# Query layer of a graph network: both copies of turned rows on ScalarE, and a new order of the layer's work

## The edit

In the query layer, the copy of turned rows from PA into the row tile is taken from VectorE's program and put into ScalarE's, behind the copy from PB that ScalarE already makes. The layer's list of lengths and its lane offsets are replaced: they add up to 572 where they added up to 651, and the lanes lie 115, 114 and 111 apart, with 232 from the last lane to the first one's next pair, where they lay 162, 162, 163 and 164 apart.

```diff
--- before.py
+++ after.py
@@ -65,9 +65,9 @@
            (12, 1, 13, 7, 17, 5, 4, 9, 1, 4, 1, 15, 6, 2, 3, 11, 4, 1, 1, 1, 27, 2, 10, 11, 8, 5,
             14, 2, 23, 9, 4, 3, 1, 8, 1, 10, 5, 8, 2, 11, 4, 4, 5, 10, 20, 3, 14, 17, 5, 6, 7, 2,
             13, 1, 1, 1, 1, 15, 17, 3, 6, 9, 10, 21, 20, 10, 1, 2, 5, 2, 1, 6, 5, 5, 14, 6, 2, 1)),
-    "l2": ((0, 162, 324, 487),
-           (18, 2, 2, 41, 39, 15, 8, 7, 5, 10, 1, 27, 1, 4, 5, 11, 3, 1, 1, 26, 56, 1, 4, 6, 15, 4,
-            19, 10, 10, 1, 15, 57, 2, 21, 6, 1, 1, 2, 1, 13, 1, 9, 97, 13, 21, 21, 1, 9, 7)),
+    "l2": ((0, 115, 229, 340),
+           (20, 3, 8, 19, 6, 27, 4, 12, 4, 21, 5, 13, 11, 4, 18, 22, 2, 1, 13, 4, 19, 6, 1, 11, 21,
+            38, 19, 7, 18, 9, 5, 16, 10, 11, 14, 10, 15, 1, 1, 7, 12, 16, 24, 23, 3, 8, 3, 3, 24)),
     "d3": ((0, 777, 1541, 2404),
            (74, 317, 183, 97, 241, 4, 209, 218, 213, 4, 240, 5, 347, 291, 809, 37)),
     "l3": ((0, 120, 240, 360),
@@ -1258,6 +1258,7 @@
                 if (yield P.place("outT")):
                     a.wait_ge(P.store[l], i * (16 * P.stores) + 16 * P.stores)
                 yield from each(P, i, l, "outT", lambda l: xu_rows(l, 0), lambda l: turned_rows(PB[l]), ACT.Copy)
+                yield from each(P, i, l, "outT", lambda l: xu_rows(l, 1), lambda l: turned_rows(PA[l]), ACT.Copy)
                 yield from sum_of(P, i, l, STATE, 1, SQ, "rowsu")
 
             P2.loop(a, layer2)
@@ -1601,10 +1602,6 @@
                 if (yield P.place("u")):
                     d.wait_ge(late_mask[l], i * (16 * 2) + 16 * 2 * (1 + P0.n(l)))
                 yield from tt(P, i, l, "u", on(SQ), on(Y), lambda l: S[l][3], ALU.mult)
-                if (yield P.place("outT")):
-                    d.wait_ge(P.store[l], i * (16 * P.stores) + 16 * P.stores)
-                    d.wait_ge(P.s[l], P.at(i, l, "outT"))
-                    d.tensor_copy(xu_rows(l, 1), turned_rows(PA[l])).then_inc(P.s[l], 1)
 
             P2.loop(d, layer2)
             handed_on("hold2", "mx2", "den2", "s2")
```

## What the kernel has to compute

```python
edge_index = jnp.stack([src, dst])
...
x = _layernorm(x + _L2_gnn_ref(x, edge_index, edge_attr_16, ...))
...
def _L2_gnn_ref(...):
    q = (x @ Wq + bq).reshape(n, H, DH)
    k = (x @ Wk + bk).reshape(n, H, DH)
    v = (x @ Wv + bv).reshape(n, H, DH)
    e = (edge_attr @ We + be).reshape(-1, H, DH)
    ke = k[src] + e
    ve = v[src] + e
    logits = (q[dst] * ke).sum(-1) / jnp.sqrt(jnp.float32(DH))
    m = jax.ops.segment_max(logits, dst, num_segments=n)
    p = jnp.exp(logits - m[dst])
    denom = jax.ops.segment_sum(p, dst, num_segments=n)
    alpha = p / (denom[dst] + 1e-16)
    out = jax.ops.segment_sum(alpha[:, :, None] * ve, dst, num_segments=n)
    x_r = x @ Wskip + bskip
    g = jax.nn.sigmoid(jnp.concatenate([out, x_r, out - x_r], axis=-1) @ Wbeta)
    out = g * x_r + (1.0 - g) * out
    ...
```

## Where the time went without the edit

| | before |
|---|---|
| median time, 3 runs | 6271.75 us |
| the profiled execution's own time | 6262.08 us |
| span of the profiled execution | 6260.3 us |
| granted TensorE clock, mean | 0.962 of full speed |
| TensorE matmul busy | 5316.3 us (85%) |
| GpSimd busy | 4795.5 us (77%) |
| VectorE busy | 4608.3 us (74%) |
| ScalarE busy | 3716.1 us (59%) |

### Profiler output for the unedited kernel

One profiled execution on the slowest core, in us unless ns is written; L12 is line 12 of the kernel. 1 busy time (PEld: TensorE's weight loads), 2 busy tenths in 40 slices (PEclk: granted clock), 3 DMA queues, 4 the chain that ended last, 5 costly groups with the idle time before them and its releaser, 6 DMA issues.

```text
span 6260.3 us, 83369 instructions
## 1 busy us (share of the span) xinstructions
PE 5316.3 (85%) x14969; PEld 2394.6 (38%) x14969; DVE 4608.3 (74%) x7024; ACT 3716.1 (59%) x6506; POOL 4795.5 (77%) x3808
## 2 busy tenths in 40 slices
PE   3899898886998788888898886888888898788887
PEld 2444444443444333333333332333333343333333
DVE  2666666665676788888888866888888444388886
ACT  1888888886565234443444433444444777688886
POOL 4888888878887888888888828888884788877767
PEclk9999999998999899999999998999999999899999
DMA  2777777778875222222222205555553899965553
GB/s 52 180 185 188 189 189 185 186 181 136 150 149 123 56 47 52 50 50 49 52 49 47 45 17 140 149 154 150 154 152 100 200 217 214 213 130 110 117 117 66
DMA packets 1006547, 780.71 MB, mean 125 GB/s; under 512 B 708339, under 2 KB 913967, under 8 KB 1006394
## 3 DMA queue, kind: packets, MB, share of 16 engines
q1 hardware_dynamic: 816794, 618.16, 41.2%
q0 software_dynamic: 189600, 161.13, 13.4%
HBM read 424.22 MB, written 354.40 MB: 124 GB/s over the span
## 4 chain that ended last, share of the span: by engine, by line
PE 39%; SPq 18%; DVE 15%; issue 13%; ACT 9%; POOL 4%; DMA 2%; DVEq 1%; ACTq 0%; POOLq 0%
PE PA L876 22%; PE PB L876 14%; SPq L474 10%; ACT SQ L1143 5%; SPq L459 3%; SPq L462 3%; DVE XD L1418 2%; DVE Y L1418 2%; DVE H L1418 1%; POOL TILE L723 1%; POOL MAPV L739 1%; DVE MX L1418 1%; DVE H L1444 1%; DMA UN<-MB 1%; PE PA L961 1%
## 5 line engine op out<-in xcount | busy, mean ns | idle before, releaser
L723 POOL DMA_INDIRECT TILE<-T,MAPV x800 | 1112.1, 1390 | 362.3 <-issue 357.8
L1143 ACT ACTIVATE SQ<-SQ 128x500 f32<-128x500 f32 (+2 forms) x1800 | 1096.0, 617 | 206.2 <-DVE SQ L1487 161.6
L1143 ACT ACTIVATE SQ<-PA,VEC 128x500 f32<-128x500 f32 x950 | 638.7, 672 | 474.8 <-PE PA L876 356.8
L842 POOL DMA_INDIRECT out<-ROWS,SCATI x400 | 532.6, 1332 | 207.6 <-issue 118.1
L876 PE MATMUL PA<-SQ,AVG 128*128 128x500 f32 x1200 | 645.9, 626 | 22.9 <-ACT SQ L1143 20.6
L739 POOL DMA_INDIRECT BIG<-T,MAPV x400 | 496.6, 1241 | 202.8 <-issue 202.8
L739 POOL DMA_INDIRECT BIG<-x,DSTI x400 | 503.7, 1259 | 183.2 <-issue 121.3
L739 POOL DMA_INDIRECT MAPV<-MAP,SRCI x400 | 520.9, 1302 | 123.6 <-issue 121.0
L739 POOL DMA_INDIRECT BIG<-x,SRCI x400 | 504.4, 1261 | 121.9 <-issue 121.9
L770 POOL DMA_INDIRECT MAP<-MAPV,SCATI x400 | 498.1, 1245 | 121.9 <-issue 115.2
L1143 ACT ACTIVATE SQ<-PB,VEC 128x500 f32<-128x500 f32 x750 | 499.3, 668 | 104.1 <-PE PB L876 103.7
(11 more groups left out here) (293 smaller groups left out, 11870.9 us busy)
## 6 DMA issues: line engine op xcount, KB each, us to landing
T<-ROWS SPq DMA_DIRECT2D x150, 448.0 KB
MA<-MASKS SPq DMA_DIRECT2D x400, 125.0 KB
T<-ROWS SPq DMA_DIRECT2D x300, 112.0 KB
XD<-xT SPq DMA_DIRECT2D x200, 125.0 KB
XG<-BIG POOLq DMA_DIRECT2D x50, 500.0 KB
XN<-H SPq DMA_DIRECT2D x200, 125.0 KB
UN<-MB SPq DMA_DIRECT2D x200, 125.0 KB
MB<-MASKS SPq DMA_DIRECT2D x200, 125.0 KB
```

The costliest lines, as they stand in the source:

```text
L723: g.indirect_dma_start(tile[l][0:TE, c:c + cols], None, table, bass.IndirectOffsetOnAxis(index(q * J2 + h * J + j), 0)).then_inc(P.got[l], 16)
L842: g.indirect_dma_start(out, bass.IndirectOffsetOnAxis(SCATC(q * J2 + h * J + j), 0), ROWS[l][0:TE, c:c + D], None, bounds_check=N - 1, oob ...
L1143: a.activation(o(l), in_(l), f, **kw).then_inc(P.s[l], 1)
```

## Forecast, written ahead of the run

The prediction took GpSimd's gathers, about 20.5 us a pair, to bound the query layer: 13 us won back by compute plus 2 us of shorter drain, 6271.75 - 15 = about 6257 us, 8 in 10 between 6234 and 6277.

## On the chip

The edit hardly moved the run time (-0.33%).

The changed kernel takes 6246.83 us, the median of 5 runs (6242.96 to 6253.35), against 6271.75 us: the ratio is 0.9967, with a 95% interval of 0.9956 to 0.9977. It is faster, by some 21 to 25 us. The profiled execution took 6242.96 us, its span is 6241.2 us.

A forecast was written before the change was run, and what follows sets the result against it.

The forecast's parts named there:

- The 15: Query layer: total forecast gain in us, 13 from compute catching up with GpSimd's gathers and 2 from a shorter drain.
- VectorE's 0.69 us a pair, 35 us in all if VectorE sets the pace: Query layer: moving the copy frees VectorE of 0.69 us a pair, 35 us in 50 pairs if it alone paces.
- ScalarE has plenty of room: Query layer: ScalarE, busy 77.02 of 160 us, can take the copy, whose like there takes 0.579 us.
- GpSimd's gathers fix its pace at 20.5 us a pair, which the change doesn't touch, so that the compute side can win back at most 15 us: Query layer: GpSimd has no room, so faster compute soon waits for gathers; at most 15 us, 13 taken.
- Two us from a shorter drain: End of the query layer, up to the next layer's gathers: a slightly shorter drain gives 2 us.
- The rival: the gathers are stretched by VectorE's work and shorten with it: Query layer gathers, 1.459 us in the mean, shorten with VectorE's work: gain up to 35 us; no chance of its own.
- The rival: the bunched lanes make the in-order engines wait, 25 us: Query layer, new timetable: waits cost 0.5 us a pair more than the copy frees, 6297 us; slower by over 0.3%: 0.17.

## Review

### Why the prediction was right, and where its reasons were not

The time, 6246.83 us, lies in the range of 6234 to 6277 and below the 6257 forecast: 25 us gained where 15 were named. The 15 were worked out from GpSimd's gathers, which did not set the pace, so that they lay near 25 is in part luck: the gain is what is left of larger effects that pull against each other.

The main cause of the gain is that the move takes 0.69 us of work a pair out of VectorE's program, and that the new order makes this count. With the new order but the copy kept on VectorE the kernel took 6338.21 us (ratio to the kernel before 1.0128, 80 us slower), with both parts 0.9967: in the new order the move is worth 101 us. With the copy moved but the old order kept it took 6299.8 us (1.0067): there the move costs 42. How much of the 101 us is the copy's work, two runs tell roughly. With all but 8 of the copy's 512 columns left out on VectorE, 0.52 us a pair, the new order gained back 24 us (1.0090); with 0.68 us of VectorE work a pair put back, the changed kernel lost 40 us (1.0031), more than the whole gain. TensorE's clock moved with it in both, so neither figure is VectorE's work alone. The rest of the 101 us is VectorE's wait of 1.68 to 2.38 us for turned rows, which the copy brought in half of the pairs, and a lower clock (0.89 against 0.96 from 3920 to 4720 us); these two were not run apart.

- **VectorE's 0.69 us a pair, 35 us in all if VectorE sets the pace.** The size was about right for the new order (24 us for 0.52 us a pair, 40 for 0.68) and wrong for the old one, of whose rows it was read: with all but 8 of the copy's 512 columns left out, the kernel before stayed at 1.0002. VectorE was 89% busy there (143.06 of 160 us), but the copy ran while TensorE worked from the scan of the denominators to the keys, and VectorE waited 0.51 us at that stretch's end anyway. The Trainium skill says in "Perfetto Trace Analysis", section "Identifying the Most-Contended Engine", that the engine with the highest occupancy is the one to optimize first. For VectorE this case's runs bear that out in the new order (1.0031 against 0.9967) and not in the old (1.0002). The next step that the Trainium skill gives on that page, section "Optimization Strategy", is to find the gaps on the engine and what blocks it there; here that is the wait behind TensorE at that stretch's end, which grew from 23.1 to 31.3 us in 800 us when the copy was cut.
- **ScalarE has plenty of room.** True by its busy share, 77.02 of 160 us, and not enough: behind its first copy, in the old order, stood a bias that TensorE waits for. The second copy there made every pair some 0.47 us longer and, with more falls of the clock, the kernel 42 us slower. In the new order, cutting that copy to 8 columns changed nothing (0.9963 against 0.9967).
- **GpSimd's gathers fix its pace at 20.5 us a pair, which the change doesn't touch, so that the compute side can win back at most 15 us.** This is the step that failed. From the first gather to the last it was 20.47 us a pair before and 19.96 after, and from TensorE's turn of the first pair to that of the last the time fell by 27.2 us. With four of the twelve gathers left out, the kernel before stayed at 0.9993; the changed kernel gained 14 us, some 12 of them in the first three spacings of turns. An engine that never pauses need not be what the others wait for: TensorE turned the last pair 14.8 us after its last gather's end, 13.6 in the changed kernel.
- **Two us from a shorter drain.** It became 4.6 us longer, 71.2 us from the last turn to the next layer's first gather where it was 66.6.
- **The rival: the gathers are stretched by VectorE's work and shorten with it.** They did get shorter, from 1.402 to 1.359 us in the mean of all 600, but not for that reason as far as the runs show: with the copy cut to 8 columns in the old order the mean stayed at 1.402, and with the new order alone, where VectorE still copies, it was 1.348.
- **The rival: the bunched lanes make the in-order engines wait, 25 us.** Something of the kind is there, under the gain: the clock of TensorE falls more often. The rows below, of the changed kernel, are the turns of lanes 0 and 1 in two rounds (a round is one pair of each lane), and matmuls after them.

```profile
4276.28 0.59 PE L944 MATMUL PA<-IDN,TILE 125*128 125x125 f32 x4
...
4279.17 2.03 PE L876 MATMUL PA<-SQ,B 72*128 72x500 f32 x2 [1.87 <-ACT SQ L1143]
...
4281.84 1.88 PE L876 MATMUL PA<-RW,B 72*128 72x500 f32 x2
...
4291.47 0.59 PE L944 MATMUL PA<-IDN,TILE 125*128 125x125 f32 x4
...
4297.49 1.00 PE L876 MATMUL PA<-SQ,B 72*128 72x500 f32 x2
...
4358.48 0.59 PE L944 MATMUL PA<-IDN,TILE 125*128 125x125 f32 x4
...
4361.37 1.10 PE L876 MATMUL PA<-SQ,B 72*128 72x500 f32 x2 [1.87 <-ACT SQ L1143]
...
4370.37 0.59 PE L944 MATMUL PA<-IDN,TILE 125*128 125x125 f32 x4
```

In the first round, after 1.87 us of idling, the two rows from SQ and RW took 2.03 and 1.88 us where such a row takes 1.00 to 1.10, which is the lower of the clock's two levels (1.2 in place of 2.4 GHz), and these turns lie 15.19 us apart. In the other round the clock stayed at its full level, and they lie 11.89 apart. The idling alone does not decide it: it is 1.87 us in both rounds. What else the fall depends on stays open. Eight of eleven rounds have such a fall, and there the spacing is above 11.9 by 22 us in sum, an estimate of what the falls cost. In the kernel before only three turns in the steady run of pairs come late in this way, by some 1.7 us each. The mean clock:

```profile
3920.00:4720.00 800.00, 689.32 (x2082) 300.01 (x2083) 710.68 (x1121) 383.29 (x810) 657.86 (x467) 0.99 0.59 153
```

```profile
3920.00:4720.00 800.00, 711.15 (x2136) 329.73 (x2135) 706.71 (x1108) 417.60 (x870) 653.87 (x480) 0.96 0.61 156
```

The first row is the kernel before, the second the changed one. Behind the stretch stand busy us and count of TensorE, its weight load, VectorE, ScalarE and GpSimd, then TensorE's clock, the DMA share and GB/s. That the gain would be near 45 us without the falls is argued, not run.

What stays open is why the gathers got shorter, how the 80 us of the order alone divide between the wait and the clock, and what brings the clock down.

### What to carry to other kernels

Before work is moved off a busy engine, find the wait that ends the stretch in which it runs: here the engine still waited there, so the work was hidden and its removal freed nothing. The receiving engine's idle share said little; what counted was what stood behind the new instruction in its program. Where engines run in a fixed order, the placing of work and the order are best judged as one change: here the move alone cost 42 us and the order alone 80, and both together gained 21 to 25. Compare the granted clock too when only an order changes.

### What the runs showed of the hardware that was not expected

GpSimd's indirect gathers in the query layer took from 1.21 to 2.16 us in the kernel before; the mean was 1.402 us there and 1.359 in the changed kernel. They followed each other at 0.30 us, and the profile shows no longer wait of theirs in either kernel.

The order of the program reached the clock: the same matmuls in another order had a mean granted clock of 0.99 (before), 0.96 (changed), and 0.89 (new order alone) from 3920 to 4720 us. With the new order alone VectorE stood 1.68 us behind TensorE's turns at full clock and 2.38 us at the lower level.
